# Transposing the third block of gathered rows at full height, in a fused two-layer mixture-of-experts and attention kernel

## The chip, the cores and the metric

The kernel runs on one core of a Trainium2 chip. The metric is device time in microseconds (us). A core has TensorE (PE in the rows, its weight loads shown apart as PEld), VectorE (DVE), ScalarE (ACT), GpSimd (POOL) and SyncE (SP), each with its own instruction stream; they meet at semaphores.

## The reference

2048 tokens of width 128 go through half a feed-forward step, attention, and another half feed-forward step with the same weights. Each feed-forward step has a shared expert and 8 routed ones. Cut to the routed part:

```python
dispatch = order[:, :capacity]            # capacity = int(1.25 * 2048 / 8) = 320 rows per expert
xg = xf[dispatch]                         # gathered rows, (8, 320, 128)
gate = silu(einsum('ech,ehi->eci', xg, rg))
up = einsum('ech,ehi->eci', xg, ru)
eout = einsum('eci,eih->ech', gate * up, rd)
routed = zeros_like(xf).at[dispatch.reshape(-1)].add(contrib.reshape(-1, h))
```

All is float32.

## The kernel before

**Slots.** The hidden dimension is cut into tiles of 128. One slot is one hidden tile of one unit, a unit being a chunk of 512 tokens through the shared expert (8 tiles) or one routed expert with its 320 rows (4 tiles). In slot n TensorE runs `gate_up(n)` (lines 441 to 443: three passes for gate into `psG`, three for up into `psU`, because a float32 product is made of a high and a low part) and, two slots late, `down(n - 2)` (line 516 for shared units, 523 for experts). Between them ScalarE makes the silu (line 713) and VectorE the product `Hd` (line 828). Everything else hangs on half slots of this loop; the tables at the head of the file and the loop over units fix the order on each engine by hand.

**An expert's rows.** GpSimd starts three indirect gathers per expert (line 1173) into a ring `xg` of six buffers, [128 partitions, 3 blocks, 131 columns] each, blocks of 128, 128 and 64 rows, from the table in memory. The ring was set to zero once at the start, and the third block's gather writes partitions 0 to 63 only. One and a half slots ahead of the expert's first slot (one slot for the very first) TensorE's `gathered` turns the three blocks into bank `psM[0]` (line 592, three transposes, a matrix multiply against the identity `ident`). ScalarE copies columns 0 to 319 to `xgT_hi` (line 746), VectorE makes the remainder `xgT_lo` (line 987) and four small vectors (lines 990 to 994), and the expert's first `gate_up` waits for `xgT_lo`. After an expert, `out_turn` transposes its result back (line 599), VectorE scales it to `yw` (line 1017), and GpSimd scatters it (line 1187, three more indirect transfers). GpSimd's order is the list `POOL_STAGES`: in the first layer gathers and scatters alternate from the fourth expert on.

In what follows an expert is counted 0 to 7 in each layer. A form such as 64*128 in a row is the rows by the columns of the array that the instruction uses.

Of the kernel before, what the change touches and what calls it, by code (L numbers as in the profile page):

```python
# [14 lines left out]
P = 128  # L15
# [75 lines left out]
def macaron_block_kernel(nc, x, w_gate_up, w_down, w_attn, w_router, consts, out):  # L91
# [15 lines left out]
    T, H = x.shape  # L107
# [17 lines left out]
    BLOCKS = [(j * P, min(P, CAP - j * P)) for j in range((CAP + P - 1) // P)]  # L125
    NB = len(BLOCKS)
# [9 lines left out]
    RAW_RING, XG_RING, YW_RING, H_RING, XA_RING = 4, 6, 3, 3, 3  # L136
# [46 lines left out]
    with ExitStack() as ctx:  # L183
        def sb(name, shape, dt=F32):
            return ctx.enter_context(nc.sbuf_tensor(name, shape, dt))
# [12 lines left out]
        ident, block_mask = cst[:, 0:P], cst[:, P:2 * P]  # L198
# [29 lines left out]
        xg = sb("xg", [P, XG_RING, NB, ROW])  # L228
# [113 lines left out]
        def gidx(l, e):  # L342
            return l * E + e
# [84 lines left out]
        def _(pe):  # L428
            reader = [None, None]

            def take(bank, *read):

                if reader[bank]:
                    pe.wait_ge(*reader[bank])
                reader[bank] = read
                return psM[bank]
# [150 lines left out]
            def gathered(le):  # L587
                g = gidx(*le)
                ps = take(0, xg_lo_done, g + 1)
                pe.wait_ge(rows_in[g % XG_RING], 16 * NB * (g // XG_RING + 1))  # L590
                for j, (r0, n) in enumerate(BLOCKS):
                    mm = pe.transpose(ps[:, r0:r0 + n], xg[0:n, g % XG_RING, j, 0:H], ident[0:n, 0:n])  # L592
                mm.then_inc(xg_turned, 1)

            def out_turn(u):
# [57 lines left out]
            def a_out(c):  # L653
                ps = take(0, attn_added, c + 1)
                pe.wait_ge(mix_sb, c + 1)
                for t in range(TPC):
                    mm = pe.matmul(ps[:, t * P:(t + 1) * P], xaT[:, c % XA_RING, t * P:(t + 1) * P],
                                   mix[:, t * BPC // TPC, :], start=True, stop=True)
                mm.then_inc(attn_ps, 1)

            do = dict(warm=warm, transpose=transpose, route=route, rank=rank, slot_map=slot_map_of, gathered=gathered, out_turn=out_turn,
                      a_turn=a_turn, a_gram=a_gram, a_gq=a_gq, a_kq=a_kq, a_pv=a_pv, a_mix=a_mix, a_out=a_out)

# [575 lines left out]
```

## Time and profile before

| | |
|---|---|
| median of 3 runs | 314.1 us (313.82 to 314.38) |
| profiled execution: device time | 311.82 us |
| profiled execution: span of the core | 310.0 us |
| TensorE busy | 294.3 us, 95% |
| VectorE busy | 209.4 us, 68% |
| GpSimd busy | 133.7 us, 43% |
| ScalarE busy | 125.3 us, 40% |

The span is the time from the first to the last instruction that the profiler saw; the device time has 1.82 us more around it. A busy share is an average over stages with different limits, and TensorE's instructions overlap in the records (the next one starts before the one ahead ends), so what a stretch of TensorE costs is read from starts, not from durations.

### The profile page before, as it was taken

How to read it: one execution, taken by the hardware profiler on the slowest of the kernel's cores; microseconds unless marked ns; L12 is line 12 of the kernel's file. 1: busy time of each engine (PE TensorE's matmuls, PEld its weight loads, DVE VectorE, ACT ScalarE, POOL GpSimd, SP SyncE). 2: the span in 40 equal slices, each digit the busy share in tenths (PEclk: the TensorE clock that was granted, in tenths of full speed). 3: DMA queues.
4: the chain of work that ended last, by engine and by line, in shares of the span. 5: the costliest groups of instructions: out<-in, count | busy, mean ns of one | idle time of the engine just before them, and what ended most of it. 6: DMA issues, size and time to landing. Idle time of an engine off the chain costs nothing.

```text
span 310.0 us, 5573 instructions
## 1 busy us (share of the span) xinstructions
PE 294.3 (95%) x1877; PEld 253.2 (82%) x1877; DVE 209.4 (68%) x749; ACT 125.3 (40%) x284; POOL 133.7 (43%) x153
## 2 busy tenths in 40 slices
PE   2878999999999999999989999999999999999996
PEld 0567888788888888889877889888898888888886
DVE  4999999576565543675779889966445555553474
ACT  2645453444433332255553563343233343333221
POOL 7666132884777763030114120210775577745000
PEclk9999999999999999999999999999999999999999
DMA  7479843493111110620001000111121012100462
GB/s 216 183 233 346 270 132 81 110 313 119 49 44 43 45 38 28 201 71 3 0 0 34 3 2 0 38 36 37 39 43 37 34 45 44 42 32 30 143 185 86
DMA packets 25935, 26.62 MB, mean 86 GB/s; under 512 B 2866, under 2 KB 19380, under 8 KB 25780
## 3 DMA queue, kind: packets, MB, share of 16 engines
q1 hardware_dynamic: 18052, 18.49, 18.7%
q0 software_dynamic: 3072, 5.31, 6.3%
q10 hardware_dynamic: 4784, 2.48, 2.8%
q8 instruction: 15, 0.25, 0.3%
q14 instruction: 12, 0.10, 0.1%
HBM read 16.25 MB, written 10.01 MB: 85 GB/s over the span
## 4 chain that ended last, share of the span: by engine, by line
PE 83%; DVE 12%; DMA 2%; issue 1%; POOL 1%; ACT 1%; DVEq 0%
PE psD L516 15%; PE psD L523 11%; PE psG L441 8%; PE psU L441 7%; PE psU L443 7%; PE psG L442 7%; PE psU L442 7%; PE psG L443 7%; PE psM L592 2%; PE psM L554 2%; PE psM L599 2%; DVE stat L839 1%; PE psM L617 1%; DMA X<-x 1%; PE psM L516 1%; DMA xg<-rows,slot_row 1%
## 5 line engine op out<-in xcount | busy, mean ns | idle before, releaser
L713 ACT ACTIVATE S<-psG 128x512 f32<-128x512 f32 (+1 forms) x127 | 65.6, 517 | 130.1 <-PE psU L443 129.6
L828 DVE TENSOR_TENSOR Hd<-S,psU 128x512 f32<-128x512 f32 (+1 forms) x127 | 73.9, 582 | 57.6 <-ACT S L713 53.3
L516 PE MATMUL psD<-wd,Hd 128*128 128x128 f32 x480 | 64.7, 276 | 0.0
L516 PEld LDWEIGHTS psD<-wd,Hd 128*128 128x128 f32 x480 | 61.7, 191 | 3.6
L1173 POOL DMA_INDIRECT xg<-rows,slot_row x48 | 45.9, 956 | 36.3 <-DMA rows<-XN 14.1
L1187 POOL DMA_INDIRECT sums<-yw,home x48 | 46.0, 958 | 30.7 <-DVE yw L1017 18.9
L523 PE MATMUL psD<-Hd,wd 128*128 128x320 f32 x128 | 44.6, 432 | 0.0
L1134 POOL TENSOR_TENSOR rstd<-var_eps,mhalf 128x4 f32<-128x4 f32 x11 | 11.5, 1045 | 60.8 <-DVE var_eps L849 60.8
L441 PE MATMUL psG<-xgT_hi,wgu_hi 128*128 128x320 f32 x64 | 32.3, 505 | 0.3 <-DVE Hd L828 0.2
L441 PE MATMUL psG<-xT_hi,wgu_hi 128*128 128x512 f32 (+1 forms) x67 | 32.2, 480 | 0.0
L442 PE MATMUL psU<-xT_lo,wgu_hi 128*128 128x512 f32 (+1 forms) x67 | 25.8, 385 | 0.0
L441 PE MATMUL psU<-xT_hi,wgu_hi 128*128 128x512 f32 (+1 forms) x67 | 25.8, 385 | 0.0
L443 PE MATMUL psU<-xT_hi,wgu_lo 128*128 128x512 f32 (+1 forms) x67 | 25.8, 384 | 0.0
L442 PE MATMUL psG<-xT_lo,wgu_hi 128*128 128x512 f32 (+1 forms) x67 | 25.8, 384 | 0.0
L443 PE MATMUL psG<-xT_hi,wgu_lo 128*128 128x512 f32 (+1 forms) x67 | 25.7, 384 | 0.0
L1017 DVE TENSOR_SCALAR yw<-psM,wsl 128x128 f32<-128x128 f32 (+1 forms) x48 | 13.7, 342 | 13.2 <-PE psM L599 13.2
L523 PEld LDWEIGHTS psD<-Hd,wd 128*128 128x128 f32 x128 | 21.2, 189 | 0.5
L686 ACT ACTIVATE XN<-X,shift,rstd 128x128 f32<-128x128 f32 x44 | 18.1, 484 | 5.2 <-POOL shift L1135 5.2
L441 PE MATMUL psU<-xgT_hi,wgu_hi 128*128 128x320 f32 x64 | 19.9, 311 | 0.0
L443 PE MATMUL psU<-xgT_hi,wgu_lo 128*128 128x320 f32 x64 | 19.8, 310 | 0.0
L442 PE MATMUL psG<-xgT_lo,wgu_hi 128*128 128x320 f32 x64 | 19.8, 309 | 0.0
L443 PE MATMUL psG<-xgT_hi,wgu_lo 128*128 128x320 f32 x64 | 19.7, 308 | 0.0
(158 smaller groups left out, 525.6 us busy)
## 6 DMA issues: line engine op xcount, KB each, us to landing
raw<-w_gate_up SPq DMA_DIRECT2D x20, 256.0 KB, 4.0
sums<-zeros SPq DMA_DIRECT2D x16, 256.0 KB, 6.5
sums<-sums SPq DMA_DIRECT2D x16, 256.0 KB, 3.2
rows<-XN ACTq DMA_DIRECT2D x8, 262.0 KB, 3.6
wd<-w_down SPq DMA_DIRECT2D x1, 2048.0 KB, 9.6
X<-x SPq DMA_DIRECT2D x3, 256.0 KB, 5.5
xg<-rows,slot_row POOLq DMA_INDIRECT x48, 2.6
sums<-yw,home POOLq DMA_INDIRECT x48, 2.2
```

What stands on the lines that cost most here:

```text
L441: pe.matmul(ps[:, c0:c1], wgu_hi[:, o:o + P], hi, start=True, stop=False)
L442: pe.matmul(ps[:, c0:c1], wgu_hi[:, o:o + P], lo, start=False, stop=False)
L443: mm = pe.matmul(ps[:, c0:c1], wgu_lo[:, o:o + P], hi, start=False, stop=True)
L516: mm = pe.matmul((psM[0] if late else psD[u % 2])[:, tokens], Hd[:, n % H_RING, tokens], wd[:, ht * P:(ht + 1) * P], start=(k == 0 and t i ...
L523: mm = pe.matmul(psD[u % 2][:, 0:N], wd[:, ht * P:(ht + 1) * P], Hd[:, n % H_RING, 0:N], start=(k == 0), stop=(k == tiles - 1))
L686: ins = act.activation(XN[:, t, 0:H], X[:, t, :], ACT.Identity, bias=shift[:, k, t:t + 1], scale=rstd[:, k, t:t + 1])
L713: act.activation(S[:, n % 2, 0:N], psG[n % 2][:, 0:N], ACT.Silu).then_inc(silu_done, 1)
L828: dve.tensor_tensor(Hd[:, n % H_RING, 0:N], S[:, n % 2, 0:N], psU[n % 2][:, 0:N], ALU.mult)\
L1017: ins = dve.tensor_scalar(yw[0:n, g % YW_RING, j, :], psM[1][0:n, j * P:(j + 1) * P], wsl[0:n, g % XG_RING, j:j + 1], None, ALU.mult)
L1134: then(pool.tensor_tensor(rstd[:, k, ts], var_eps[:, k, ts], mhalf[:], ALU.pow))
L1173: pool.indirect_dma_start(out=xg[0:n, g % XG_RING, j, :], out_offset=None, in_=rows_dram[l], in_offset=bass.IndirectOffsetOnAxis(ap=slot_r ...
L1187: pool.indirect_dma_start(out=sums_dram[l], out_offset=bass.IndirectOffsetOnAxis(ap=home[0:n, g % XG_RING, j:j + 1], axis=0), in_=yw[0:n, ...
```

## The change

The third transpose of each expert takes all 128 partitions of its block and the whole identity in place of 64 of each. It therefore writes columns 256 to 383 of the bank in place of 256 to 319; columns 320 to 383 come from the zeros that lie in partitions 64 to 127 of the block, and nobody reads them. Number and order of the instructions on each engine stay as they are.

```diff
-                for j, (r0, n) in enumerate(BLOCKS):
-                    mm = pe.transpose(ps[:, r0:r0 + n], xg[0:n, g % XG_RING, j, 0:H], ident[0:n, 0:n])
+                for j in range(NB):
+                    mm = pe.transpose(ps[:, j * P:(j + 1) * P], xg[:, g % XG_RING, j, 0:H], ident)
                 mm.then_inc(xg_turned, 1)
```

## Rows read from the trace of the kernel before

**Rows 1.** The page: busy time, share of the span, number of instructions.
```profile
PE 294.3 (95%) x1877; PEld 253.2 (82%) x1877; DVE 209.4 (68%) x749; ACT 125.3 (40%) x284; POOL 133.7 (43%) x153
```

**Rows 2.** The page: the chain that ended last, by engine.
```profile
PE 83%; DVE 12%; DMA 2%; issue 1%; POOL 1%; ACT 1%; DVEq 0%
```

**Rows 3.** Stretches of both layers' experts: length, busy time by engine, PEclk, DMA, GB/s.
```profile
65.60:105.40 39.80, 39.80 (x230) 34.24 (x229) 23.65 (x74) 17.16 (x40) 27.78 (x30) 1.00 0.30 96
230.20:270.00 39.80, 39.80 (x229) 34.24 (x228) 22.06 (x71) 15.74 (x37) 27.13 (x29) 1.00 0.16 42
```

**Rows 4.** TensorE groups by form: the shorter transposes. Count, busy us, mean ns.
```profile
L592 PE MATMUL psM<-cst,xg 64*128 64x64 f32 x16 | 4.4, 273 | 0.0
L599 PE MATMUL psM<-cst,oT 128*64 128x128 f32 x16 | 4.4, 272 | 0.0
```

**Rows 5.** Timeline of TensorE, second layer, expert 1: start us, us, what.
```profile
230.22 0.58 PE L592 MATMUL psM<-cst,xg 128*128 128x128 f32 x3
...
230.98 0.31 PE L442 MATMUL psG<-xgT_lo,wgu_hi 128*128 128x320 f32 x1
```

**Rows 6.** The same place, timeline of weight loads.
```profile
230.53 0.13 PEld L592 LDWEIGHTS psM<-cst,xg 64*128 64x128 f32 x1 [0.17 <-issue]
```

**Rows 7.** Timeline of TensorE, four full transposes ahead of a gate matmul.
```profile
173.79 0.60 PE L540 MATMUL psM<-cst,XN 128*128 128x128 f32 x4
...
174.46 0.39 PE L442 MATMUL psG<-xT_lo,wgu_hi 128*128 128x512 f32 x1
174.69 0.39 PE L443 MATMUL psG<-xT_hi,wgu_lo 128*128 128x512 f32 x1
```

**Rows 8.** Timeline of TensorE, an `out_turn`, whose third transpose is 128*64.
```profile
78.00 0.49 PE L599 MATMUL psM<-cst,oT 128*128 128x128 f32 x3
78.32 0.70 PE L523 MATMUL psD<-Hd,wd 128*128 128x320 f32 x2
```

**Rows 9.** Timelines of ScalarE and VectorE behind the transposes of rows 5.
```profile
230.84 0.43 ACT L746 CAST xgT_hi<-psM 128x320 fp32r<-128x320 f32 x1 [0.52 <-PE psM L592]
...
231.37 0.49 DVE L987 TENSOR_TENSOR xgT_lo<-psM,xgT_hi 128x320 fp32r<-128x320 f32 x1 [0.47 <-ACT xgT_hi L746]
...
232.44 0.49 DVE L828 TENSOR_TENSOR Hd<-S,psU 128x320 f32<-128x320 f32 x1
```

**Rows 10.** Weight load and next matmul of that expert's first `gate_up`.
```profile
231.99 0.19 PEld L441 LDWEIGHTS psG<-xgT_hi,wgu_hi 128*128 128x128 f32 x1
...
232.41 0.31 PE L442 MATMUL psG<-xgT_lo,wgu_hi 128*128 128x320 f32 x1
```

**Rows 11.** First layer, expert 0: timelines of VectorE, GpSimd, weight loads, TensorE.
```profile
59.43 0.49 DVE L987 TENSOR_TENSOR xgT_lo<-psM,xgT_hi 128x320 fp32r<-128x320 f32 x1 [2.71 <-ACT xgT_hi L746]
59.84 1.18 DVE L990 TENSOR_SCALAR first<-xg 128x3 f32<-128x3 f32 x1
...
59.69 1.30 POOL L1161 TENSOR_TENSOR wgu_lo<-raw,wgu_hi 128x512 fp32r<-128x512 f32 x1
...
60.04 0.19 PEld L441 LDWEIGHTS psG<-xgT_hi,wgu_hi 128*128 128x128 f32 x1 [0.28 <-issue]
...
62.31 0.19 PEld L441 LDWEIGHTS psG<-xgT_hi,wgu_hi 128*128 128x128 f32 x1 [0.42 <-DVE Hd L828]
...
62.56 0.31 PE L442 MATMUL psG<-xgT_lo,wgu_hi 128*128 128x320 f32 x1
```

**Rows 12.** GpSimd, first layer: first scatter; last gather, of expert 7, and its landing.
```profile
73.41 1.01 POOL L1187 DMA_INDIRECT sums<-yw,home  x1 [3.63 <-DVE yw L1017]
...
102.55 0.90 POOL L1173 DMA_INDIRECT xg<-rows,slot_row  x1 [0.30 <-issue]
...
DMA to landing us min/median/max: 2.4/2.4/2.4
```

**Rows 13.** TensorE at expert 7 of the first layer: first transposes.
```profile
105.38 0.38 PE L592 MATMUL psM<-cst,xg 128*128 128x128 f32 x2
```

**Rows 14.** Expert 0, first layer: the chain's gather, and TensorE's wait for it.
```profile
55.03 3.09 DMA xg<-rows,slot_row
...
58.26 0.61 PE L592 MATMUL psM<-cst,xg 128*128 128x128 f32 x3 [0.59 <-DMA xg<-rows,slot_row]
```

## The prediction

> **What bounds the kernel now.** I read the page first, then the stretches, then the timelines around one expert. TensorE is busy 95% of the span [rows 1] and makes up 83% of the chain that ended last, VectorE 12% [rows 2]. In the experts' stretches of both layers TensorE has no idle time at all in 39.8 us, in which six experts pass, 6.63 us each [rows 3], at a granted clock of 1.00, the 2.4 GHz level. So whatever TensorE stops doing there is time gained, until something else is waited for. What else is close is the question of this case.
>
> **What the third transpose costs now.** Three transposes and the first pass of the next `gate_up` lie between the start of the first transpose, 230.22, and the start of line 442, 230.98 [rows 5]: 0.76 us. A place where no transpose is cut shows what these should cost. There four transposes start at 173.79, and line 442 at 174.46, so four transposes and one pass of 512 columns take 0.67 us; a pass of 512 columns is 0.23 us by the next two starts (174.46, 174.69), which leaves 0.44, or 0.11 us per transpose of 128x128 [rows 7]. An expert's pass of 320 columns is then about 0.23 x 320/512 = 0.145 us. Three full transposes ahead of it would cost 3 x 0.11 + 0.145 = 0.475 us. Now they cost 0.76. The difference is **0.285 us per expert**. It sits around the third transpose alone: the weight load for it starts only at 230.53 after 0.17 us in which the loader waited for nothing the profile shows [rows 6]. All 16 third transposes have the form 64*128 [rows 4], a use of half the array's rows.
>
> `out_turn` helps to say what it is. Its third transpose is also cut, but to 64 columns of the array (128*64) [rows 4], and its three take 78.32 - 78.00 = 0.32 us, 0.11 each, with no gap [rows 8]. So it is the change in rows, on the way in and out, that costs, and not a shorter instruction as such. The Trainium skill, TensorEngine Tiling, section Key Properties, says that changing the tiling mode drains TensorE. Rows 5 agree for a change in rows; rows 8 show no such drain for a change in columns, so the rule as written would also promise something at line 599 that isn't there. The same page, section Instruction Overhead, speaks against the change: it gives each matmul about 60 cycles of overhead and says that a free dimension of 1 costs as much as 60. By an estimate from that page the 64 columns are nearly free now, and 128 cost 68 cycles more, some 28 ns at 2.4 GHz; no run here shows it yet.
>
> In the sum the 64 more columns that stream are inside the 0.11 us that a full transpose takes, so 0.285 is net of them.
>
> **What else is late next, per expert.** The expert's first `gate_up` waits for `xgT_lo`, behind transposes, ScalarE's copy and VectorE's subtraction [rows 9]. This chain gains only what the third transpose gains itself: it starts 0.09 us earlier (now with its load at 230.53 [rows 6], 0.20 behind the second at 230.22 + 0.11 = 230.33 [rows 5]; then 0.11 behind), and copy and subtraction keep their times. TensorE comes 0.285 earlier. `xgT_lo` ends at 231.86, the weight load that waits for it starts at 231.99 [rows 9, 10]. For expert 0, where TensorE did wait, the load followed the end of `xgT_lo` (59.92) by 0.12 us [rows 11], so after the change the load can start at 231.86 - 0.09 + 0.12 = 231.89. A load that was waited for is followed by line 442 after 62.56 - 62.31 = 0.25 us [rows 11], which gives line 442 at 232.14. TensorE alone would want it at 232.41 - 0.285 = 232.125 [rows 10]. So 0.02 us is given back: **0.27 us per expert**. Behind it VectorE's `Hd` (ends 232.93 [rows 9]) is needed by the load one slot on, at about 233.4: an expert's 6.63 us less 0.61 for `gathered` (0.76 - 0.145) and 0.32 for `out_turn` are four slots of 1.42, and one of them is added to 231.99. `Hd` comes 0.09 earlier for a need that is 0.27 earlier, so of 0.5 us of room 0.3 is left.
>
> **Where the gain ends: two places in the first layer.** Expert 0: the load at 62.31 waits for `Hd` [rows 11], which stands behind line 990 on VectorE, and that took 1.18 us for three columns; it ended at 61.02, with GpSimd's tensor operation of 59.69 to 60.99 [rows 11], and I take that as its hold-up. That doesn't move with the transposes. Expert 0 gives **0** (bound above: 0.09, the chain's own gain).
>
> Expert 7: GpSimd issues without a pause from 73.41 to the last gather of expert 7 at 102.55: 24 issues, 29.14/23 = 1.27 us each [rows 12]. It starts when `yw` of expert 0 is there, which comes after the transposes of experts 0 and 1, so it moves forward by 0 + 0.27 only. The gather lands 2.4 us behind its issue, at 104.95 [rows 12], and TensorE can start 0.14 us behind a landing (58.12 to 58.26 [rows 14]), at 105.09; before, it comes at 105.38 [rows 13]. After the change the data allow 105.09 - 0.27 = 104.82, while TensorE would come at 105.38 - 6 x 0.27 = 103.76. It waits about 1.06 us, and of 1.62 us only 0.56 is left; less 0.03 for a first transpose that starts on an empty engine (0.61 for three at expert 0, 0.58 otherwise [rows 14, 5]): 0.53. Expert 7's own 0.27 follows: **0.80 us for the first layer**.
>
> **Second layer.** There gathers run well ahead of TensorE, since they start before any scatter. Expert 0 is followed by a shared unit's slot and has no `xgT_lo` to wait for soon: 0.285. Seven more at 0.27: **2.18 us**. The attention stage between only starts earlier, as do the scatters and the last loads of the sums, which start from the last expert.
>
> **Sum.** 0.80 + 2.18 = 2.98 us. Span 310.0 - 2.98 = 307.0; the profiled execution's 311.82 becomes 308.84. That execution is 2.3 us below the median of the runs (0.7%), and I carry the saving over unchanged: 314.1 - 3.0 = **311.1 us**, 0.95% less.
>
> **The rivals.**
> - A, GpSimd doesn't hold expert 7 (it pulls forward more than I think, or later issues land sooner): 15 x 0.27 + 0.285 = 4.3 us, 309.8. Against it: the unbroken issue row [rows 12]. 8%.
> - B, the chain over `xgT_hi` and `xgT_lo` binds fully, so that each expert gains only its 0.09: 15 x 0.09 = 1.4 us, 312.7. For it: the load has only 0.01 us over the 0.12 at present [rows 9, 10]; against: the load is issued 0.17 us earlier than the array needs it (0.42 against 0.25 behind it [rows 10, 11]). 14%.
> - C, attention swallows the first layer's 0.8, by VectorE, which is on the chain there: 2.2 us, 311.9. 8%.
> - D, the change doesn't remove the gap, because it belongs to something else at this place than the form (its operands, a fresh buffer). Then nothing is saved and 64 more columns stream. They cost between nothing (within 0.2%: 6%) and half a full transpose, 0.055 us; 15 x 0.055 = 0.8 us gives 314.9, slower by 0.26% (4%). It decides from 0.04 us per expert up. Against it: rows 7 and 8, transposes at other places without any gap; and the first two at this very line are 0.11 apart.
> - My forecast: 60%.
>
> A measurement of this kernel can tell about 0.2% from no change. A, B, C and the forecast are faster by more: 90%; D splits into 6% same and 4% slower. The range reaches from A to B, 309.8 to 312.8, and the forecast's own range is 310.5 to 311.7, from expert 0 giving 0.09 and 0.285 everywhere to some 0.05 less at each.
>
> **What the changed profile would show.** The third transpose in form 128*128, x48 in one group; weight loads without the 0.17 us ahead of it; line 442 about 0.50 us behind the first transpose. The load of the expert's first `gate_up` follows `xgT_lo` by 0.12 and line 442 follows that by 0.25. In the first layer TensorE idles about 1 us for the gather ahead of expert 7, with the granted clock at 1.00. Experts in the second layer have a period of 6.36 us where they had 6.63. Wrong would be: a gap that stays, TensorE waiting at `xgT_lo` or `Hd` for more than 0.05 us per expert, or no wait at expert 7.

## The result and the profile after

| | before | changed |
|---|---|---|
| median of 19 runs | 312.11 us (310.72 to 314.39) | 310.80 us (308.12 to 311.25) |
| profiled execution: device time, span | 311.82, 310.0 us | 311.18, 309.3 us |
| mean granted clock of the profiled execution | 1.00 | 0.989 |

The ratio of the runs is 0.9921, with a 95% interval of 0.9899 to 0.9942: the change is faster, by 0.6 to 1.0%. The two medians, however, lie only 1.31 us apart, 0.4%. I had forecast 3.0 us, 0.95%. The means of the same runs are 2.22 us apart (312.48 and 310.25). The time itself came close to my 311.1, but the step from one median to the other did not. Finding out why needed the clock.

The clock stands on the page of the changed kernel (span in 40 slices of 7.7 us, in tenths of full speed):

```profile
PEclk9977999999999999999999999999999999999999
```

and in two stretches of that execution (start and end, length, busy time and count of TensorE, of its weight loads, of VectorE, ScalarE, GpSimd; PEclk, DMA share, GB/s):

```profile
16.80:19.00 2.20, 0.10 (x1) 0.00 (x0) 2.17 (x14) 0.60 (x1) 2.20 (x3) 1.00 0.41 120
20.00:27.00 7.00, 7.00 (x29) 6.40 (x28) 5.09 (x26) 2.30 (x4) 2.44 (x3) 0.51 0.99 323
```

TensorE is idle from 16.9 to 19.0, waiting for the first mask, and from 20.0 to 26.8 us it is held at the 1.2 GHz level. This is 30 us ahead of the first instruction that the change touches, which starts at about 60 us. The profiled execution of before had the same idle time and kept its clock (the same two stretches of it):

```profile
16.80:19.00 2.20, 0.13 (x3) 0.06 (x3) 2.13 (x15) 0.60 (x1) 2.20 (x3) 1.00 0.42 120
20.00:27.00 7.00, 7.00 (x47) 6.15 (x44) 6.79 (x30) 3.81 (x7) 3.19 (x4) 1.00 0.99 332
```

So the two profiles start the changed part with a handicap of their own. Lining up the same matmul in both, the changed kernel is 2.24 us behind at 57 us. From the first transpose of gathered rows to the start of the last matmul it then takes 245.72 us where before took 248.72: **2.99 us less. I had summed 2.98.** That they agree to 0.01 is luck: in all profiles of the two kernels, those of the experiments below among them, this stretch takes 248.36 to 248.72 us in three executions with the transposes of before and 245.24 to 245.78 us in four with the changed ones, so single pairs give 2.6 to 3.5 us and the means 2.95.

The place of rows 5 and 6, in the changed kernel (timelines of TensorE and of weight loads, second layer, expert 1):

```profile
231.40 0.49 PE L592 MATMUL psM<-cst,xg 128*128 128x128 f32 x3
...
231.88 0.31 PE L442 MATMUL psG<-xgT_lo,wgu_hi 128*128 128x320 f32 x1
```

```profile
231.14 0.52 PEld L592 LDWEIGHTS psM<-cst,xg 128*128 128x128 f32 x3
231.62 0.19 PEld L441 LDWEIGHTS psG<-xgT_hi,wgu_hi 128*128 128x128 f32 x1
```

It takes 0.48 us from the first transpose to line 442, against 0.76 [rows 5], and the 0.17 us ahead of the third weight load [rows 6] is gone. The group by form has all three transposes in one:

```profile
L592 PE MATMUL psM<-cst,xg 128*128 128x128 f32 x48 | 7.9, 274 | 1.5 <-DMA xg<-rows,slot_row 1.4
```

Six experts of the second layer pass in 38.2 us instead of 39.8 [rows 3], again without idle time:

```profile
231.40:269.60 38.20, 38.20 (x230) 33.47 (x229) 21.93 (x71) 15.74 (x37) 26.34 (x28) 1.00 0.15 42
```

The wait for `xgT_lo` of the same expert, against rows 9 and 10, VectorE:

```profile
232.46 0.49 DVE L987 TENSOR_TENSOR xgT_lo<-psM,xgT_hi 128x320 fp32r<-128x320 f32 x1 [0.38 <-ACT xgT_hi L746]
```

the weight load:

```profile
233.07 0.19 PEld L441 LDWEIGHTS psG<-xgT_hi,wgu_hi 128*128 128x128 f32 x1 [0.26 <-issue]
```

and TensorE:

```profile
233.32 0.31 PE L442 MATMUL psG<-xgT_lo,wgu_hi 128*128 128x320 f32 x1
```

`xgT_lo` ends at 232.95, the load follows by 0.12 and line 442 by another 0.25, the same two delays as in rows 11. The start of the load is now set by the wait.

Expert 7 of the first layer (GpSimd's last gather), against rows 12 and 13:

```profile
104.47 0.90 POOL L1173 DMA_INDIRECT xg<-rows,slot_row  x1 [0.30 <-issue]
```

its landing, as the view of this tile's DMA gives it:

```profile
DMA to landing us min/median/max: 2.4/2.4/2.4
```

and TensorE:

```profile
105.61 0.70 PE L523 MATMUL psD<-Hd,wd 128*128 128x320 f32 x2
107.01 0.52 PE L592 MATMUL psM<-cst,xg 128*128 128x128 f32 x3 [0.69 <-DMA xg<-rows,slot_row]
```

Without the 2.24 us of this execution the gather is issued at 102.23, 0.32 earlier than before, while TensorE comes more than a microsecond earlier. It waits: the transposes start 1.12 us behind the last matmul ahead of them, where 0.27 is normal. In the records TensorE is idle for 0.69 us of it.

And expert 0 of the first layer, VectorE's small operation as in rows 11:

```profile
62.07 1.18 DVE L990 TENSOR_SCALAR first<-xg 128x3 f32<-128x3 f32 x1
```

and GpSimd at that time, whose weight split covers it:

```profile
61.92 1.29 POOL L1161 TENSOR_TENSOR wgu_lo<-raw,wgu_hi 128x512 fp32r<-128x512 f32 x1
```

### The profile page after: what moved, and what is told of

It reads as the page before. It is cut to its first block, busy times and chain, and to the rows that moved or that the text cites. A ratio compares the mean times of both kernels' runs of the same rounds, so it can differ in the third digit from the quotient of the medians.

```text
span 309.3 us, 5573 instructions
## 1 busy us (share of the span) xinstructions
PE 293.9 (95%) x1877; PEld 254.3 (82%) x1877; DVE 208.5 (67%) x749; ACT 125.6 (41%) x284; POOL 133.1 (43%) x153
## 4 chain that ended last, share of the span: by engine, by line
PE 75%; DVE 9%; POOL 8%; issue 4%; DMA 3%; ACT 1%; DVEq 0%
PE psD L516 16%; PE psD L523 7%; PE psG L441 7%; PE psU L441 6%; PE psU L443 6%; PE psG L442 6%; PE psU L442 6%; PE psG L443 6%; POOL xg L1173 4%; POOL sums L1187 4%; PE psM L554 2%; DMA xg<-rows,slot_row 2%; DVE stat L839 1%; PE psM L592 1%; PE psM L617 1%
## 5 line engine op out<-in xcount | busy, mean ns | idle before, releaser
L516 PEld LDWEIGHTS psD<-wd,Hd 128*128 128x128 f32 x480 | 62.6, 193 | 3.6
L516 PE MATMUL psD<-wd,Hd 128*128 128x128 f32 x480 | 65.4, 278 | 0.0
L441 PE MATMUL psG<-xgT_hi,wgu_hi 128*128 128x320 f32 x64 | 29.8, 465 | 0.5 <-DVE xgT_lo L987 0.3
L686 ACT ACTIVATE XN<-X,shift,rstd 128x128 f32<-128x128 f32 x44 | 18.1, 484 | 5.2 <-POOL shift L1135 5.2
L442 PE MATMUL psU<-xgT_lo,wgu_hi 128*128 128x320 f32 x64 | 19.8, 309 | 0.0
```

The costliest lines, as they stand in the source:

```text
L441: pe.matmul(ps[:, c0:c1], wgu_hi[:, o:o + P], hi, start=True, stop=False)
L442: pe.matmul(ps[:, c0:c1], wgu_hi[:, o:o + P], lo, start=False, stop=False)
L516: mm = pe.matmul((psM[0] if late else psD[u % 2])[:, tokens], Hd[:, n % H_RING, tokens], wd[:, ht * P:(ht + 1) * P], start=(k == 0 and t i ...
L686: ins = act.activation(XN[:, t, 0:H], X[:, t, :], ACT.Identity, bias=shift[:, k, t:t + 1], scale=rstd[:, k, t:t + 1])
```

## The experiments

### Does the clock part the executions, and do both kernels have it?

The theory (M): executions of either kernel are of several kinds, by whether and for how long the clock is lowered near 20 us, and within a kind the change is worth what the profiles say. Rivals: only the changed kernel loses the clock; or the times spread without regard to it. The first two runs are the two kernels again, unchanged.

> The kernel before, unchanged, so that each execution's granted clock is seen beside its time. Theory M (the executions of both kernels are of two kinds, one at a mean granted clock of 1.00 and one with a stretch of 6.83 us at the 1.2 GHz level some 20 us into the span, which costs 2.24 us by the first 40 matmuls and stays to the end): some executions at 1.00 with 310.7 to 312, others at 0.989 to 0.994 with 313 to 314.4. Theory N (only the changed kernel loses the clock): all at 1.00. Theory O (times spread without regard to the clock): both clocks at all times.

> The changed kernel, unchanged. Theory M: executions at 1.00 take 308.1 to 309.0, 2.9 us less than those of the kernel before at 1.00, and those at 0.989 take 310.6 to 311.3, 2.9 less than its like; the shares of the two kinds differ by chance. Theory N: the kernel before has none at 0.989, and the shares differ for good.

The other two have warm-up matmuls in TensorE's idle time:

```diff
-    (1, "rank", 0), (2, "transpose", 2), (3, "route", 1), (8, "rank", 1), (9, "slot_map", 0), (11, "transpose", 3),
+    (1, "warm", 9), (1, "rank", 0), (2, "transpose", 2), (3, "route", 1), (8, "rank", 1), (9, "slot_map", 0), (11, "transpose", 3),
```

> The kernel before with nine more warm-up matmuls (9 x 0.216 = 1.9 us at the 2.4 GHz level) in the 2.1 us in which TensorE waits for the first mask at 16.9 to 19.0 us, so that TensorE is busy there. Theory M, with that idle time as what the clock falls after: no execution below 1.00, times 310.7 to 312. If something else lowers the clock: both kinds remain. If the warm-up delays the rank matmuls: some 0.1 to 0.3 us more.

> The changed kernel with the same nine warm-up matmuls. Theory M: all at 1.00, 308.1 to 309.0, and 2.9 us (0.93%) less than the kernel before with the same warm-up, in each execution and in the medians. A theory by which the change is worth only the 1.3 us between the two medians: 1.3 less.

Measured, medians by mean granted clock, number of executions in brackets:

| kernel | all | at 0.989 | at 0.993 to 0.995 | at 0.999 or 1.00 |
|---|---|---|---|---|
| before, run beside the others | 312.80 (29) | 313.50 (16) | 311.83 (7) | 311.12 (6) |
| before again | 312.63 (12) | 313.14 (8) | 311.53 (4) | none |
| changed, first runs | 310.80 (19) | 310.88 (12) | 310.15 (3) | 308.62 (4) |
| changed again | 310.37 (12) | 310.41 (10) | 310.11 (1) | 307.79 (1) |
| before, warm-up in the idle time | 311.48 (12) | none | none | 311.48 (12) |
| changed, warm-up in the idle time | 308.02 (6) | none | none | 308.02 (6) |

The clock does part the executions, in both kernels. Of the 52 executions of before in this table and beside the last experiments (11), the 29 at 0.989 took 312.59 us or more and the 23 at a higher mean clock 312.47 or less. I had expected the middle kind at 313 to 314.4 too; it took 311.0 to 312.5. At 0.989 changed and before are 2.3 to 3.1 us apart (313.14 - 310.88 to 313.50 - 310.41), at 1.00 2.5 to 3.3, over few executions. A mean clock of 0.989 over a span of 309.3 us means 2 x 0.011 x 309.3 = 6.8 us at half clock, and 0.994 about half of that, as the trace of "before again" shows (its stretch behind the idle time):

```profile
20.00:27.00 7.00, 7.00 (x39) 6.18 (x37) 6.40 (x29) 2.56 (x5) 2.44 (x3) 0.76 1.00 327
```

The share of executions with a lowered clock is the same: 42 of 52 of before and 26 of 31 of the changed kernel. So the rival that only the changed kernel loses the clock has fallen.

The warm-up removes it. The idle stretch is now full and the clock stays, in the kernel before:

```profile
16.80:19.00 2.20, 2.08 (x13) 0.77 (x11) 2.13 (x15) 0.60 (x1) 2.20 (x3) 1.00 0.40 110
20.00:27.00 7.00, 7.00 (x46) 6.14 (x44) 6.79 (x30) 3.81 (x7) 3.22 (x4) 1.00 1.02 328
```

None of the 36 executions of the five kernels that have it was below 0.999. With it, before and changed are 311.48 - 308.02 = 3.46 us apart in the medians, and 248.36 - 245.39 = 2.97 us from the first gathered transpose to the last matmul. The other 0.5 us of the medians doesn't seem to come from the changed part; in the profiled pair the second execution is already 0.86 us earlier at 25 us, ahead of it. The times fit that: at full clock too they fall into two groups, for before 310.7 (2 executions) and 311.3 to 311.9 (10), for the changed kernel with warm-up, in this series and the one below, 307.5 to 307.7 (6) and 308.3 to 309.1 (6). Group against group the change is worth 3.0 and 2.8 us by the medians. What makes these two groups wasn't tested.

What this says of the first comparison is partly an inference, since the clocks of those 19 executions of before weren't listed: its times are spread from 310.7 to 314.4 with 8 of 19 above 312.5, which by the border above makes 8 of the slower kind, and a median of such a mixture moves with the share of each kind. Before's median is one of its faster kinds, the changed kernel's one of its slower kind (12 of 19). Over all executions 37 of 71 of before and 22 of 31 of the changed kernel are of the slower kind; these are too few to tell that difference from chance. The ratio, 0.9921, was the same in the second comparison (0.9892 to 0.9949), where the medians were 2.4 us apart.

### Rows or columns?

The third block is turned by an ordinary matmul against the identity, of which rows and columns can be chosen apart (with `rows` and `cols` 128 and 64, 64 and 128, 64 and 64). Float32 makes two instructions of it (x2 in the rows). In this section "columns" are those of the identity, which stream through the array.

```diff
-                for j, (r0, n) in enumerate(BLOCKS):
-                    mm = pe.transpose(ps[:, r0:r0 + n], xg[0:n, g % XG_RING, j, 0:H], ident[0:n, 0:n])
+                for j in range(NB - 1):
+                    mm = pe.transpose(ps[:, j * P:(j + 1) * P], xg[:, g % XG_RING, j, 0:H], ident)
+                mm = pe.matmul(ps[:, 2 * P:2 * P + cols], xg[0:rows, g % XG_RING, 2, 0:H], ident[0:rows, 0:cols],
+                               start=True, stop=True)
```

> The kernel before, the third block turned by an ordinary matmul against the identity in place of a transpose, with all 128 rows of the block and 64 columns of the identity. Theory R (the row tiling's switch costs): no gap around it; from the first transpose to line 442 about 0.45 to 0.48 us. Theory S (a short instruction, 64 columns, costs as such): about 0.76 us.

> The same with 64 rows and 128 columns of the identity (the last 64 output columns are zeros and nobody reads them). Theory R: the gap is there, about 0.76 us from the first transpose to line 442. Theory S: no gap, about 0.48 us.

> The same with 64 rows and 64 columns, the control for the two before: an ordinary matmul of the size that the transpose had. Theory R: about 0.76 us, whether transpose or not. A theory by which the transpose mode at 64 rows makes the gap: about 0.45.

The same expert, timelines of TensorE, for 128 rows and 64 columns:

```profile
229.39 0.38 PE L592 MATMUL psM<-cst,xg 128*128 128x128 f32 x2
229.61 0.33 PE L593 MATMUL psM<-cst,xg 128*128 128x64 f32 x2
...
229.98 0.31 PE L442 MATMUL psG<-xgT_lo,wgu_hi 128*128 128x320 f32 x1
```

for 64 rows and 128 columns:

```profile
232.30 0.38 PE L592 MATMUL psM<-cst,xg 128*128 128x128 f32 x2
232.61 0.49 PE L593 MATMUL psM<-cst,xg 64*128 64x128 f32 x2
...
233.28 0.31 PE L442 MATMUL psG<-xgT_lo,wgu_hi 128*128 128x320 f32 x1
```

and for 64 rows and 64 columns, with its weight loads:

```profile
232.52 0.38 PE L592 MATMUL psM<-cst,xg 128*128 128x128 f32 x2
232.83 0.43 PE L593 MATMUL psM<-cst,xg 64*128 64x64 f32 x2
...
233.45 0.31 PE L442 MATMUL psG<-xgT_lo,wgu_hi 128*128 128x320 f32 x1
```

```profile
232.83 0.30 PEld L593 LDWEIGHTS psM<-cst,xg 64*128 64x128 f32 x2 [0.17 <-issue]
233.19 0.19 PEld L441 LDWEIGHTS psG<-xgT_hi,wgu_hi 128*128 128x128 f32 x1
```

From the first transpose to line 442 these take 0.59, 0.98 and 0.93 us. With 64 rows the gap is there whatever the columns, with 128 it is not. It costs 0.93 - 0.59 = 0.34 us in an ordinary matmul; 64 more columns cost 0.98 - 0.93 = 0.05. The levels were off for all three (0.59 against my 0.45 to 0.48, 0.98 and 0.93 against 0.76), since I hadn't counted the second instruction; the order of the cases is what theory R (the switch of rows) says, and theory S (a short instruction) would have it the other way round. One execution each took 309.74 us for 128 rows (clock 1.00), 315.38 (0.995) and 315.22 (0.989) for 64.

The starts show where it goes. With 128 rows throughout, a weight load starts together with the matmul ahead of its own (in the changed kernel the third transpose starts at 231.62, and so does the load of line 441). Behind a change of rows it starts only with its own matmul, 0.20 us behind the start of the one ahead: 232.83 and 233.19 stand in both timelines. Not all of the 0.34 us lies there: the two instructions of 64 rows and 64 columns are themselves 0.16 us apart, and those of 128 rows and 64 columns 0.06.

### Per switch or per instruction?

These lines stand in place of the three transposes of the kernel before:

```diff
+                mm = pe.transpose(ps[:, 0:P], xg[:, g % XG_RING, 0, 0:H], ident)
+                for r0, j in ((P, 1), (P + 64, 1), (2 * P, 2)):
+                    mm = pe.transpose(ps[:, r0:r0 + 64], xg[0:64, g % XG_RING, j, 0:H], ident[0:64, 0:64])
```

> The kernel before with the second block turned in two transposes of 64 rows too (both take partitions 0 to 63, so its upper 64 rows are left out and the result is not the reference's). Rows go 128, 64, 64, 64, 128. If each switch of the rows costs (two here as in the kernel before): 0.76 plus at most one more transpose, 0.02 to 0.11 us, so 0.78 to 0.87. If each 64-row instruction costs on its own: 0.76 + 2 x 0.14 or more, above 1.0 us.

```profile
230.92 0.27 PE L591 MATMUL psM<-cst,xg 128*128 128x128 f32 x1
231.12 0.40 PE L593 MATMUL psM<-cst,xg 64*128 64x64 f32 x3
231.45 0.41 PE L441 MATMUL psG<-xgT_hi,wgu_hi 128*128 128x320 f32 x1
231.70 0.31 PE L442 MATMUL psG<-xgT_lo,wgu_hi 128*128 128x320 f32 x1
```

0.78 us from the first transpose to line 442, as for switches: three transposes of 64 rows in a row cost hardly more than one. What costs is going from 128 rows to 64 (0.20 us between starts instead of 0.11) and back (0.15 to line 441; 0.03 in the changed kernel). Between the three it is 0.11 and 0.06 us. Its one execution took 312.64 us (clock 0.995).

### Where the first layer's gain went

The changed kernel with warm-up is the base. First it was run again, then with one gather a place earlier, then with one weight split a place later:

```diff
-    ("add_outputs", 0, 2), ("gather", 0, 6), ("add_outputs", 0, 3), ("gather", 0, 7), ("add_outputs", 0, 4),
+    ("add_outputs", 0, 2), ("gather", 0, 6), ("gather", 0, 7), ("add_outputs", 0, 3), ("add_outputs", 0, 4),
```

```diff
-    ("ffn_rms", 3), ("split", 8), ("split", 9), ("gather", 0, 0), ("gather", 0, 1), ("split", 13), ("gather", 0, 2),
+    ("ffn_rms", 3), ("split", 8), ("split", 9), ("gather", 0, 0), ("gather", 0, 1), ("gather", 0, 2), ("split", 13),
```

> The changed kernel with nine more warm-up matmuls once more, as the base of the next two on the same chip: 307.6 to 308.7, all at clock 1.00.

> The same, with GpSimd's gather of expert 7 in the first layer issued one place earlier in its list (ahead of the scatter of expert 3 in place of behind it), 3.8 us earlier. Theory P (GpSimd's order, not the transposes, takes back 0.8 us of the first layer's gain at expert 7): TensorE no longer waits there, and the time falls by 0.8 us, to about 307.2. Rival: what was taken back goes to another wait (a scatter that comes later, a ring that is full): less than 0.3 us.

> The same as the last, with GpSimd's split of weight piece 13 moved behind the gathers of expert 2, so that it no longer runs beside VectorE's small operation behind the transposes of expert 0. Theory Q (that operation of 1.18 us is held up by it): it takes about 0.2 us, and expert 0 gives its 0.29 us and more, 0.3 to 0.5 us less than the last kernel. Rival: it takes 1.2 us again, for another reason, and the time stays.

Medians of 6: 308.18 (as expected), 307.71 (where the theory said 307.2) and 307.91 us (where it said 0.3 to 0.5 less than the one ahead), beside 312.36 for the kernel before (11 runs); ratios to it 0.9864 (0.9826 to 0.9902), 0.9849 (0.9813 to 0.9886) and 0.9856 (0.982 to 0.9892).

With the gather early, TensorE doesn't wait at expert 7 (this kernel's timeline):

```profile
96.96 0.49 PE L592 MATMUL psM<-cst,xg 128*128 128x128 f32 x3
...
103.32 0.49 PE L592 MATMUL psM<-cst,xg 128*128 128x128 f32 x3
```

From the transposes of expert 6 to those of expert 7 it is 6.36 us, like everywhere, where the base has 7.13 (first run) and 7.26 (second). So GpSimd's order did hold expert 7, for 0.77 to 0.90 us. From the first gathered transpose to the last matmul the kernel takes 244.94 us against 245.39 and 245.78, 0.4 to 0.8 less: the stage between the layers gave 0.1 to 0.3 back in these executions, which is also how far it differs between two executions of the base (0.19). In the medians it is 0.47 us less than the base of its own series and 0.31 less than the base's first series, where 0.8 was expected. The intervals of the ratios overlap, so the end-to-end gain of this step is seen in the profile and not proved by the times.

With the split later, VectorE's small operation takes 0.16 us where it took 1.31 in the kernel without this step, and expert 1's transposes come 6.76 us behind expert 0's instead of 7.40. But the next two experts need 13.63 us instead of 12.86. Timeline of VectorE, then of ScalarE, then TensorE:

```profile
59.70 0.16 DVE L990 TENSOR_SCALAR first<-xg 128x3 f32<-128x3 f32 x1
...
68.43 0.69 DVE L834 TENSOR_TENSOR wgu_lo<-raw,wgu_hi 128x512 fp32r<-128x512 f32 x1 [0.78 <-ACT wgu_hi L717]
69.43 0.49 DVE L828 TENSOR_TENSOR Hd<-S,psU 128x320 f32<-128x320 f32 x1 [0.31 <-ACT S L713]
```

```profile
67.78 1.29 ACT L717 CAST wgu_hi<-raw 128x512 fp32r<-128x512 f32 x2 [0.95 <-DMA raw<-w_gate_up]
68.97 0.76 ACT L713 ACTIVATE S<-psG 128x320 f32<-128x320 f32 x2
```

```profile
69.97 0.41 PE L441 MATMUL psG<-xgT_hi,wgu_hi 128*128 128x320 f32 x1 [0.23 <-DVE Hd L828]
```

A later split frees its raw buffer later, so the next weight piece is loaded later (SyncE's issue waits 9.7 us for GpSimd's split, 5.6 in the kernel without this step). ScalarE waits for it, and its two casts (line 717) then stand in front of its silus `S` (line 713), for which VectorE waits with `Hd`, for which TensorE waits. In the kernel without this step these casts came at 66.76 us and the wait for the load wasn't there. The hold-up at expert 0 was real, and the move that lifts it puts the same time elsewhere.

In the 12 traces in which GpSimd's split runs at that place, VectorE's small operation ends 0.03 to 0.04 us behind the end of the split, wherever it started, and so takes 0.90 to 1.41 us; in the one trace without, it takes 0.16. Of the cause the Trainium skill ("SBUF — State Buffer", Who interferes with whom) says that VectorE and GpSimd share a pair of ports as an exclusive lock, which whoever starts first holds for its whole instruction, and that an operation of VectorE with one input from SBUF, like this one, takes the pair only in one of its two-port modes. The ends agree with such a lock; which mode the operation ran in, and the lock itself, no run here shows.

## Why the prediction was right in the profile and wrong in the medians

**The cost of the cut transpose: right.** 0.285 us forecast, 0.288 measured per expert (0.766 to 0.478 from the first transpose to line 442), and it belongs to the rows. Rival D (the gap stays) has fallen.

**What is late next: right.** `xgT_lo` gives back 0.02: an expert's period falls from 6.630 to 6.366 us, 0.26 to 0.27. Rival B (only 0.09 per expert) has fallen. One expert was different: expert 2 of the first layer gains 0.13, because VectorE is busy without a pause with a weight split, `yw` and `Hd` and starts its `xgT_lo` 1.21 us behind the first transpose in both kernels, where it starts the others' at 1.15 before and at 1.06 now.

**Expert 0: right.** From its transposes to those of expert 1 it is 0.09 and 0.01 us less and 0.12 more in three pairs of executions (7.352 to 7.258, 7.231 to 7.225, 7.290 to 7.411), which is nothing within their scatter. The reason given holds: without GpSimd's split beside it expert 0 took 0.64 us less (7.40 to 6.76).

**Expert 7: right in kind.** TensorE waits for the gather; 0.85 us instead of my 1.06, of which expert 2's missing 0.14 is most, and the gather's 0.32 instead of 0.27 another 0.05. First layer 0.80 forecast, 0.86 measured to the first transposes of the second layer (164.06 to 163.21 us). That is partly luck: to the first transposes of expert 7 it is 0.69 less (47.12 to 46.43) where I had 0.53, and from there to the second layer 0.16 less (116.94 to 116.77) where I had 0.27. Rival A has fallen, and so has C: what lies between the layers kept the gain, but for 0.1 to 0.3 us either way.

**Second layer: right**, 2.18 forecast, 2.14 measured (84.65 to 82.52).

**The step that failed is the last one**: "That execution is 2.3 us below the median of the runs (0.7%), and I carry the saving over unchanged". The gap of 2.3 us was not an offset. It was the mark of a second kind of execution, with the clock lowered for 6.8 us near 20 us; all three times lie between 313.8 and 314.4, beside a profiled 311.8 at full clock, and of the 23 executions of before with a higher mean clock than 0.989 none took more than 312.47. So 314.1 was, by its time, the slower kind of before and no median of the mixture, 2.0 us above the 312.11 of 19 runs. Taking 3.0 off it gave a time near the measured 310.8 by luck, because the median of the changed kernel fell on its slower kind too. The step it gave was wrong: 1.31 us were measured between the medians, because that of before had moved to 312.11, one of its faster kinds. Against runs of one kind the saving is 2.3 to 3.5 us. In the prediction's terms the term at fault is the base of the subtraction, and not the 2.98 us that were taken off it.

## What to carry to other kernels

Before a saving is taken off a median, hold the profiled execution's own time and clock against the runs; if they differ by more than the runs scatter, the program may have kinds of executions, and a fixed part of it should be made alike (here, warm-up matmuls in an idle stretch of TensorE) before versions are compared. A matmul or transpose cut to 64 rows between others of 128 cost more here than the whole one, which was free to take because zeros lie beside the data anyway; either leave it whole or put all the cut ones together. A saving on the bounding engine can end at the next producer that is issued in a fixed order, as at expert 7: compare, place by place, how much earlier each side comes.

## What the runs showed of the hardware that I had not expected

- In the profiles without warm-up, TensorE's idle time ahead of the first mask ended at 18.1 to 19.1 us. In three it was 1.92 to 2.15 us, and the clock then fell to the 1.2 GHz level for 6.83 us; in three it was 1.43 to 1.54, and the clock fell for 3.41 us; in two it was 2.07 and 2.15, and the clock didn't fall. Idle times of 4.3 to 4.6 us at 2.5 us, of about 1.0 at 7.6, of 0.9 at 27, of 0.4 to 0.8 at 57 to 60 and of up to 0.73 at expert 7 were followed by no fall. By the mean clocks it fell in 42 of 52 executions of before, and with the idle time filled in none of 36. What parts the executions with and without it stays open.
- Single transposes of 64 rows between those of 128 cost 0.29 us, at the changes in and out. With ordinary float32 matmuls it is 0.34 us, of which 0.10 lies between the two instructions of 64 rows. A change of the array's columns (line 599) costs nothing (0.11 us per transpose [rows 8]).
- Two 64-row transposes in a row are 0.06 to 0.12 us apart, so next to its like the cut form costs about as much as a whole one (0.11 us); it is the switch that is dear.
- Transposes follow one another by 0.11 us at the 2.4 GHz level and by 0.21 us at the 1.2 GHz level (line 540 of the changed kernel's profile, at 20.1 to 20.6 us).
